# Row destinations kept as integers in the row table of a routed layer, and each block's column picked by GpSimd

### What is the reference?

```python
x2 = rmsnorm(hid, ln2_w).reshape(-1, h)
probs = jax.nn.softmax(x2 @ gate_w.T, axis=-1)
top_w, top_i = jax.lax.top_k(probs, TOPK)                # TOPK = 4
top_w = top_w / jnp.sum(top_w, axis=-1, keepdims=True)
wfull = jnp.sum(jax.nn.one_hot(top_i, E) * top_w[..., None], axis=1)
gu = jnp.einsum('th,eih->tei', x2, w1)                   # E = 16, I = 176
g, u = (gu[..., :I], gu[..., I:])
down = jnp.einsum('tei,ehi->teh', jax.nn.silu(g) * u, w2)
routed = jnp.einsum('te,teh->th', wfull, down)
return hid + (routed + shared).reshape(b, s, h)
```

### What does the change do?

The 16 columns of a row are now integers, and a cleared row carries a spare destination in them. VectorE no longer finds a block's destinations; GpSimd loads the expert of the block into a register, copies that column as the destinations, and then issues the store. SyncE frees an input buffer by a new semaphore e_dst in place of e_xl. The clearing is done by 24 DMAs from rows at another place, over 4,096 spare rows at the table's end where there were 128; ScalarE waits for it before it first writes that place.

```diff
--- before
+++ after
...
 YROWS = B * S * TOPK
-BIG = 1 << 14
-PADS = 3
-PAD = (E1 * RANKS + P) // P // PADS
+PADS = 4
+TAIL = 2 * E1
 MAGIC = 12582912.0
...
         wmag = arm[:, scores_at + 6144:scores_at + 8192]
-        xw = arm[:, probs_at + 2048:probs_at + 4096].rearrange("p (k c n) -> p k c n", k=4, c=C)
+        xw = arm[:, probs_at + 3072:probs_at + 4096].rearrange("p (k c n) -> p k c n", k=2, c=C)
...
         aT = arm[0:HALF, 3328:3840].bitcast(fp16).rearrange("p (r l n) -> p r l n", r=2, l=2)
-        hot = arm[:, 6912:7680].rearrange("p (j e) -> p j e", e=E1)
         tri16 = arm[:, 7680:7936].rearrange("p (a b) -> p a b", a=E1)
...
         PIECE = 4 * D
+        PAD_LOADS = E1 + TAIL // PADS
         PIECES = 4096 // PIECE
...
         eqk, krow = front[:, 2432:2560].rearrange("p (u k e) -> p u k e", u=2, k=TOPK), sb("krow", [P, 2, E1])
-        tables = [arm[:, 11776 + 48 * k:11776 + 48 * k + 48] for k in range(5)]
-        ejf, dstf, ejI, rbI, dstI = tables[0], tables[1], *(w.bitcast(i32) for w in tables[2:])
-        pcol, spare, tgy = sb("pcol", [P, 8]), sb("spare", [P, XB]), sb("tgy", [P, 1])
+        tables = [arm[:, 11776 + 48 * k:11776 + 48 * k + 48] for k in range(3)]
+        ejI, rbI, dstI = (w.bitcast(i32) for w in tables[:3])
+        pcol, tgy = sb("pcol", [P, 8]), sb("tgy", [P, 1])
         junk = sb("junk", [P, E1])
-        padrow = hid[:, 6:8, :].rearrange("p a n -> p (a n)")[:, 0:XROW]
-        xtab = nc.dram_tensor("xtab", (E1 * RANKS + P, XROW), f32, kind="Internal").ap()
-        ytab = nc.dram_tensor("ytab", (YROWS + XB * P, D), f32, kind="Internal").ap()
+        padrow = arm[:, probs_at:probs_at + 2 * PADS * XROW].rearrange("p (m n) -> p m n", m=2 * PADS)
+        xtab = nc.dram_tensor("xtab", (E1 * RANKS + TAIL * P, XROW), f32, kind="Internal").ap()
+        ytab = nc.dram_tensor("ytab", (YROWS + 2 * PADS * P, D), f32, kind="Internal").ap()
...
-        e_x2, e_w, e_row, e_made, e_act_side, e_pool_side, e_xt, e_xh, e_xl, e_out = (
-            sem("e_" + n) for n in "x2 w row made act_side pool_side xt xh xl out".split())
+        e_x2, e_w, e_row, e_made, e_dst, e_act_side, e_pool_side, e_xt, e_xh, e_xl, e_out = (
+            sem("e_" + n) for n in "x2 w row made dst act_side pool_side xt xh xl out".split())
         e_gu, e_th, e_act, e_at, e_ah, e_al, e_dn, e_yr, e_ys = (
...
             sp.wait_ge(pool_made, 5)
-            for n in range(PADS):
-                sp.dma_start(xtab[P * PAD * n:P * PAD * n + P * PAD, :].rearrange("(a p) n -> p a n", p=P),
-                             padrow[:, None, :].broadcast_to([P, PAD, XROW])).then_inc(ld["pad"], 16)
+            for e in range(E1):
+                sp.dma_start(xtab[RANKS * e:RANKS * e + RANKS, :].rearrange("(a p) n -> p a n", p=P),
+                             padrow[:, e % PADS, None, :].broadcast_to([P, RANKS // P, XROW])).then_inc(ld["pad"], 16)
+            for n in range(E1 * RANKS, E1 * RANKS + TAIL * P, PADS * P):
+                sp.dma_start(xtab[n:n + PADS * P, :].rearrange("(a p) n -> p a n", p=P),
+                             padrow[:, PADS:2 * PADS, :]).then_inc(ld["pad"], 16)
             for t in range(2, T):
...
                     sp.wait_ge(e_xt, r - XB + 1)
-                    sp.wait_ge(e_xl, r - XB + 2)
-                at = sp.value_load(rbI[0:1, r:r + 1], min_val=0, max_val=E1 * RANKS)
+                    sp.wait_ge(e_dst, r - XB + 1)
+                at = sp.value_load(rbI[0:1, r:r + 1], min_val=0, max_val=E1 * RANKS + TAIL * P - P)
                 sp.dma_start(xg[:, r % XB, :], xtab[bass.ds(at, P), :]).then_inc(ld_x[r % XB], 16)
...
             nc.gpsimd.memset(armK[:, 9216:10240], 0.0).then_inc(stage_zero, 1)
-            nc.gpsimd.memset(padrow, 0.0).then_inc(pool_made, 1)
-            nc.gpsimd.iota(spare[:, :], [[P, XB]], base=YROWS - BIG, channel_multiplier=1,
-                           allow_small_or_imprecise_dtypes=True).then_inc(pool_made, 1)
+            nc.gpsimd.memset(padrow[:, :, :], 0.0).then_inc(pool_made, 1)
+            pool.wait_ge(pool_made, 4)
+            nc.gpsimd.iota(padrow[:, :, D:XROW].bitcast(i32), [[P, 2 * PADS], [0, E1]], base=YROWS, channel_multiplier=1).then_inc(pool_made, 1)
             nc.gpsimd.iota(iota16[:, :], [[1, E1]], base=0, channel_multiplier=0,
...
             pool.wait_ge(pool_made, 9)
-            nc.gpsimd.iota(tok4[:, :], [[TOPK * P, T]], base=-BIG, channel_multiplier=TOPK,
+            nc.gpsimd.iota(tok4[:, :], [[TOPK * P, T]], base=0, channel_multiplier=TOPK,
                            allow_small_or_imprecise_dtypes=True).then_inc(pool_made, 1)
...
                 if b == 0:
-                    pool.wait_ge(ld["pad"], 16 * PADS)
+                    pool.wait_ge(ld["pad"], 16 * PAD_LOADS)
                 pool.wait_ge(e_row, b + 1)
...
                     dn_lo(DN_FIRST + r)
-
+                if r == 0:
+                    pool.wait_ge(e_made, 2)
+                why = "the plan clamps the expert of a block to 0..E1-1"
+                _, (e,) = nc.values_load_multi_w_load_instructions(
+                    ejI[0:1, r:r + 1], engines=(nc.gpsimd.engine,), min_val=0, max_val=E1 - 1,
+                    skip_runtime_bounds_check_because=why)
+                pool.wait_ge(ld_x[r % XB], 16 * (r // XB + 1))
+                nc.gpsimd.tensor_copy(dstI[:, r:r + 1],
+                                      xg[:, r % XB, D:XROW].bitcast(i32)[:, bass.ds(e, 1)]).then_inc(e_dst, 1)
+                pool.wait_ge(e_dst, r + 1)
                 pool.wait_ge(e_yr, r + 1)
...
                     dve.wait_ge(d_vo, VO["T", t // TB - 1, t % TB] + 1)
-                if t == T - TB:
-
-                    dve.wait_ge(ld["pad"], 16 * PADS)
                 step(ln_norm(("D", t), xs[:, t, :], hid[:, t, :]))
...
                     run(V.tensor_scalar(rbI[:, :], both[:, 0, :], float(P), None, ALU.mult))
-                    run(V.tensor_copy(ejf[:, :], both[:, 1, :]))
                     V.tensor_copy(ejI[:, :], both[:, 1, :]).then_inc(d_vofree, 1)
                     settle()
                     dve.wait_ge(d_vofree, n + 1)
                     V.tensor_copy(junk[:, 0:1], pcol[:, 3:4]).then_inc(e_made, 1)
-                    step(V.tensor_tensor(hot[:, :, :], iota16[:, None, :].broadcast_to([P, 48, E1]),
-                                         ejf[:, :, None].broadcast_to([P, 48, E1]), ALU.is_equal))
...
                 step(V.tensor_reduce(krow[:, :, :], eqk.rearrange("p u k e -> p u e k"), AX.X, ALU.add))
-                V.tensor_tensor(xrow[:, :, D:XROW], krow[:, :, :], tok4[:, two, None].broadcast_to([P, TB, E1]),
+                V.tensor_tensor(xrow[:, :, D:XROW].bitcast(i32), krow[:, :, :], tok4[:, two, None].broadcast_to([P, TB, E1]),
                                 ALU.add).then_inc(e_row, 1)
...
                 run(V.tensor_scalar(pcol[:, 4:5], pcol[:, 0:1], float(E1 - 1), None, ALU.min))
-                step(V.tensor_scalar(pcol[:, 3:4], pcol[:, 2:3], jcol[:, 0:1], float(E1 * RANKS // P), ALU.add, ALU.min))
+                step(V.tensor_scalar(pcol[:, 3:4], pcol[:, 2:3], jcol[:, 0:1], float(E1 * RANKS // P + TAIL - 1), ALU.add,
+                                     ALU.min))
                 run(V.tensor_scalar(dplan[:, 0, :], ident[:, 0:48], pcol[:, 3:4], None, ALU.mult))
...
-            def expert_rows(r):
-
-                dve.wait_ge(ld_x[r % XB], 16 * (r // XB + 1))
-                step(V.tensor_tensor_reduce(out=junk[:, :], in0=xg[:, r % XB, D:XROW], in1=hot[:, r, :], scale=1.0,
-                                            scalar=0.0, op0=ALU.mult, op1=ALU.add, accum_out=dstf[:, r:r + 1]))
-                run(V.tensor_scalar(dstI[:, r:r + 1], dstf[:, r:r + 1], spare[:, r % XB:r % XB + 1], float(BIG), ALU.min,
-                                    ALU.add))
-
             def expert_act(n):
...
                     expert_x_lo(UNITS[n + 2][1])
-                    expert_rows(UNITS[n + 2][1])
                 if n < UNITS_N:
...
                 act.wait_ge(c_pTp, T * t + n + 1)
+                if t == 0 and n == 0:
+                    act.wait_ge(ld["pad"], 16 * PAD_LOADS)
                 if t >= 1:
                     act.wait_ge(c_pv, XG * (t - 1) + n // 2 + 1)
                 copy(probT[:, 2 * n:2 * n + 2, :, :], bank[5][:, :], c_pTs)
```

### What did one profiled run look like?

The page is one execution under the profiler, slowest core; times in us unless marked ns, Lnnn a source line. Parts: engine busy times, 40 slices in busy tenths (PEclk is TensorE's granted clock), DMA queues, the critical chain, the costliest instruction groups (busy, mean ns, idle before and its releaser), DMA issues. The chain is left out here.

```text
span 843.6 us, 15797 instructions
## 1 busy us (share of the span) xinstructions
PE 670.0 (79%) x4872; PEld 502.6 (60%) x4885; DVE 658.4 (78%) x2148; ACT 446.6 (53%) x1098; POOL 169.9 (20%) x205
## 2 busy tenths in 40 slices
PE   0775776888876777577999998998999877899991
PEld 0343444565655655444887787787878655567770
DVE  7777888888887766367787888878787768988877
ACT  0332455556656766244565565555656663866652
POOL 8000000100000001000001013010201346654444
PEclk9897997999999999877999999999999989999996
DMA  9994000000110002320001002101211332344445
GB/s 347 352 351 145 2 0 7 1 8 7 33 74 7 7 1 101 134 90 1 2 11 29 26 26 81 37 26 32 73 38 40 100 96 87 91 124 134 135 144 200
DMA packets 44940, 67.60 MB, mean 80 GB/s; under 512 B 4604, under 2 KB 37212, under 8 KB 43836
## 3 DMA queue, kind: packets, MB, share of 16 engines
q1 hardware_dynamic: 39340, 54.83, 20.3%
q0 software_dynamic: 3792, 10.62, 3.5%
q10 hardware_dynamic: 1728, 1.14, 0.4%
HBM read 36.95 MB, written 29.63 MB: 79 GB/s over the span
## 5 line engine op out<-in xcount | busy, mean ns | idle before, releaser
L1361 ACT COPY arm<-bank 128x512 f32<-128x512 f32 (+6 forms) x145 | 87.1, 620 | 116.8 <-PE bank L1743 63.1
L591 POOL TENSOR_TENSOR rstd<-powin,nhalf 128x1 f32<-128x1 f32 x48 | 28.0, 589 | 476.7 <-DVE powin L663 407.8
L1964 PE MATMUL bank<-arm 128*128 128x256 f16 x768 | 98.9, 281 | 2.3 <-DVE arm L1048 2.3
L1964 PEld LDWEIGHTS bank<-arm 128*128 128x128 f16 x768 | 77.2, 101 | 20.6 <-issue 3.9
L1622 ACT ACTIVATE armW<-bank 128x512 f16<-128x512 f32 x64 | 38.2, 598 | 81.0 <-PE bank L1964 80.9
L2174 PE MATMUL bank<-arm 128*128 (+1 forms) x378 | 68.6, 319 | 1.4 <-issue 1.0
L1868 PE MATMUL bank<-arm 128*68 128x128 f32 x512 | 61.8, 274 | 2.8 <-ACT arm L1361 2.7
L1868 PEld LDWEIGHTS bank<-arm 128*68 128x68 f32 x512 | 57.5, 141 | 6.6 <-ACT arm L1361 4.6
L1437 ACT ACTIVATE arm<-arm,nmC 128x256 f32<-128x256 f32 x128 | 55.1, 499 | 11.2 <-DVE nmC L903 11.2
L1855 PE MATMUL bank<-ident,arm 128*128 128x128 f32 x256 | 40.9, 284 | 22.0 <-ACT arm L1361 21.7
L2108 PE MATMUL bank<-arm 128*128 128x256 f16 x384 | 52.8, 275 | 3.3 <-issue 3.0
(11 more groups left out here) (274 smaller groups left out, 1654.7 us busy)
## 6 DMA issues: line engine op xcount, KB each, us to landing
xtab<-hid SPq DMA_DIRECT2D x3, 5848.0 KB, 41.5
arm<-in_w_moe SPq DMA_DIRECT2D x25, 256.0 KB, 2.7
arm<-xtab SPq DMA_DIRECT2D x47, 136.0 KB, 2.1
arm<-ytab SPq DMA_DIRECT2D x3, 1024.0 KB, 6.9
arm<-in_kwT SPq DMA_DIRECT2D x1, 2048.0 KB, 8.0
arm<-in_qwT SPq DMA_DIRECT2D x1, 2048.0 KB, 8.1
arm<-in_vwT SPq DMA_DIRECT2D x1, 2048.0 KB, 7.8
arm<-in_owT SPq DMA_DIRECT2D x1, 1536.0 KB, 6.4
```

The source lines that it names most:

```text
L1361: A.copy(dst, src).then_inc(s, 1)
L1964: last = M(bank[g % 2][:, S * k:S * k + S], split_piece(kind, q)[:, w_, 512 * i + HD * at:512 * i + HD * at + HD], xT2[:, x_, i, S * b:S * ...
```

### How fast was the old version?

| | before |
|---|---|
| time, median of 3 runs | 852.92 us |
| time of the profiled execution | 845.46 us |
| its span | 843.6 us |
| granted TensorE clock, mean | 0.946 |
| TensorE busy | 670.0 us (79%) |
| VectorE busy | 658.4 us (78%) |
| ScalarE busy | 446.6 us (53%) |
| GpSimd busy | 169.9 us (20%) |
| DMA moved | 67.60 MB |

### Faster or slower?

Slower: a run takes 37.5% more time than it did.

| | before | after |
|---|---|---|
| time, median | 852.66 us (4 runs) | 1171.22 us (1170.03 to 1171.74, 4 runs) |
| time of the profiled execution | 845.46 us | 1171.74 us |
| its span | 843.6 us | 1169.9 us |
| granted TensorE clock, mean | 0.946 | 0.825 |
| TensorE busy | 670.0 us (79%) | 759.7 us (65%) |

The ratio of the runs on record is 1.3751, 95% interval 1.3711 to 1.3792; by the medians alone the changed kernel is 318.6 us slower. Executions of the old kernel fall into two groups without any change to it (of the seven measured beside the later runs three took 845.5 to 846.3 us and four 851.2 to 851.8), and its profile is of the quicker group, so a difference of a few us between the two profiles proves nothing. The loss sits in the routed blocks.

A forecast was written before the change was run, and what follows sets the result against it. TensorE was taken to set the pace, with an uncovered round trip in 42 blocks: 852.9 + 236 us idle = 1089, or 1173 at the lower clock; most blocks low gave 1149 us, range 1080 to 1205.

The forecast's parts named there:

- TensorE sets the pace; VectorE's lost work gains almost nothing: Routed stretch: TensorE busy 10.00 of 10 us, so removing roughly 0.5 us of hidden VectorE work per block gains almost nothing.
- The load waits for a copy behind the store of block r-5, and TensorE needs it directly behind that block's down product: Routed blocks 5 to 46: with four input buffers, an uncovered round trip opens in each of 42 blocks.
- The idle time: TensorE waiting between down product and next transpose: 5.4 us per block, 42 x 5.4 = 227 us, plus about 9.
- weight splits: GpSimd's splits in the chain of nine blocks, each taken as long as a store issue, 0.96 us: about 9 us.
- The 0.28 us between output and store: Round trip's step from the end of ScalarE's output to the store, taken as 0.28 us.
- The register load and the copy: GpSimd's steps in the round trip, without a price in any row, estimated at 0.9 us from SyncE's release to issue.
- TensorE's own part of a block: TensorE's matmuls in each routed block: two more us per block if they run at the lower clock level.
- 1089 us if TensorE kept the high clock: Whole kernel with the idle time but no clock loss: 852.9 + 236 = 1089 us.
- the 60: Part of the 84 us lower-clock cost in the routed blocks that was counted, expecting most blocks to run low.
- all-low sum of 1173: Whole kernel if every one of the 42 blocks ran at the lower clock, two more us each: 1173 us.
- the table's clearing: Larger clearing of the table early in the kernel, claimed to stay hidden; no size given.

### Why was the prediction right, and which of its terms were off?

**The main cause.** SyncE may refill an input buffer only when GpSimd has copied the destinations out of it, and GpSimd makes that copy behind the store of an earlier block. So each of the 42 blocks from 5 to 46 pays a round trip that nothing covers, and TensorE's clock falls while it waits. The transpose of block 4 starts at 732.1 us and that of block 46 at 1134.8 in the trace after, 9.6 us per block; before, the 47 blocks from 710.0 to 810.2 came 2.18 us apart. 42 x 7.4 = 311 us of the 318.6. With the copy alone moved ahead of the store, three blocks early, the kernel took 858.0 us against 851.2 before. With the order alone put into the old kernel, and VectorE still doing the work, it took 1144.7. So neither the integers, nor the pick itself, nor the larger clearing is the cause.

**"TensorE sets the pace; VectorE's lost work gains almost nothing" fits.** With the copy moved early and VectorE's work gone, the kernel is not faster than before: its ratio to the old one is 1.0115, interval 1.0059 to 1.0170, and TensorE is busy for 19.80 us of 20 from 760 to 780. No run took VectorE's work away and nothing else, so what that alone gains is not measured.

**"The load waits for a copy behind the store of block r-5, and TensorE needs it directly behind that block's down product" held.** With four buffers no iteration of TensorE lies between that down product and the transpose of block r. With six buffers two do, and the kernel took 878.7 us.

**The idle time, forecast as 5.4 us per block and 9 us for weight splits, 236 us in all, was 232.** From the end of a down product at 950.14 to 955.43 it is 5.29 us, the idle time that the profile gives to TensorE before the transpose, and 5.3 on average in the 34 blocks from 13 on. In blocks 5 to 12, eight and not nine, it is 6.5 on average, 9 us more in all, since a weight split (1.16 us) stands in the chain. Within it the terms were shared out otherwise. The 0.28 us between output and store was 0.76. The register load and the copy, priced at 0.9 from SyncE, showed only 0.19 between the store and the release, and the two come to 0.95 against 1.18 forecast. The old kernel with only the new order kept the 0.28, so the extra 0.48 comes with the pick. No run separated the register load from the further waits in it.

**TensorE's own part of a block is the term that was mis-sized.** The prediction gave 1089 us if TensorE kept the high clock and 1173 if every block ran at the lower level, 84 us more, and took 60 of these on the ground that most blocks would. In the trace every block from 5 on that is whole in it ran its six gate and up matmuls in 1.94 us, at the lower level, after gaps of 5.2 to 6.8 us; the mean granted clock was 0.66 from 750 to 800 us and 0.59 from 900 to 1100. TensorE's longer part of a block makes 311 - 232 = 79 us, 19 more than the 60. That, 4 us less of waiting, and 7.5 us from outside the 42 blocks that no term named make up the 22 us between the 1149 forecast and the 1171.2 measured. The result lies near the all-low sum of 1173 because small errors cancel there.

The 79 us are not all the clock's. With the gap filled by unused matmuls the same chain gave 1108.4 us, so the clock's share is about the 62.8 us between the two, 1.5 us per block and not 2.0. That it is near the 60 forecast is luck, since all blocks ran low where only most were counted. A block's own part on TensorE, from transpose to output, fell from 4.26 to 2.56 us with the gap filled, and not to the old kernel's 2.23: the gate and up products start 0.58 us behind the transpose, where it was 0.25. Over 42 blocks that is 14 us of overlap between products that the prediction had no term for. Why they start later behind a landing is not shown.

**Outside the 42 blocks.** The changed kernel reached its first routed transpose at 717.6 us, where the old one's profile has 710.0, and block 4 later still. Three things are seen. The first row load is issued at 707.0 instead of 703.9; but the old kernel with only the new order, its table and clearing untouched, has 707.2, so this is not shown to come from the change. TensorE then waits 4.43 us at 715.91 for VectorE, which was held up by one operation of 4.89 us (last section). And the load of block 4 stands behind a copy that waits for a weight split, and TensorE waits 4.08 us for it. As for the table's clearing, which moves 4.3 MB more and which the prediction called hidden: the first exponentials of the cross-attention start at 123.4 us instead of 119.6, but at 120.8 in the kernel with the early copy, which has the same clearing, and at 120.4 in the old kernel with only the new order, which has the old one. Its cost was not measured by itself; the kernel with the early copy, which has it, was 5 to 14 us slower than the old one in all.

### What carries over to other kernels?

A buffer is freed when its last reader's engine gets to it, not when the reader's work is short: put the reader's place in its engine's order, and what stands ahead of it, into the sum. Count the iterations between the instruction that frees a buffer and the one that needs it refilled; if the count is zero, the whole round trip of load and releases is paid every time, and either an earlier place for the small read (here 858.0 us for 1171.2) or two more buffers (878.7) takes nearly all of it away. If TensorE is left waiting by such a trip, price its work at the lower clock as well: here six matmuls took 1.94 us after gaps of 5 to 7 us, and 1.06 without them.

### What was not expected of the hardware?

Filling TensorE's idle time with 44 useless matmuls per block made the kernel 62.8 us faster: the granted clock was 1.00 from 900 to 920 us with them, and 0.59 from 900 to 1000 in the changed kernel without them.

In the changed kernel one small VectorE operation, whose median is 0.19 us, took 4.89 us while GpSimd worked without a pause, and TensorE then waited for what VectorE made behind it:

```profile
708.43 4.89 DVE L1218 SCALAR_TENSOR_TENSOR lg<-lg 128x32 f32<-128x32 f32 x1
...
709.05 2.28 POOL L589 TENSOR_TENSOR arm<-arm 88x512 f16<-88x512 f32 x2
...
711.28 1.29 POOL L577 TENSOR_TENSOR arm<-arm 128x256 f16<-128x256 f32 x2
...
712.53 1.39 POOL L583 TENSOR_TENSOR xs<-xs,hid 128x256 f32<-128x256 f32 x2
...
715.91 0.63 PE L2186 MATMUL bank<-ident,arm 128*88 128x128 f32 x2 [4.43 <-DVE arm L1293]
```

It ended at 713.32, just after the last of six GpSimd operations had started (713.21). It was not a single event: with the gap filled by unused matmuls, and the rest of the kernel the same, it took 4.92 us at the same place:

```profile
707.62 4.92 DVE L1218 SCALAR_TENSOR_TENSOR lg<-lg 128x32 f32<-128x32 f32 x1
```

The same operation took its usual time in the kernel before, where it ran at 705.2 and GpSimd was issuing scatters, and in the three other kernels measured (0.18 us); another VectorE operation there, 128x128, took 1.31 us beside GpSimd's, where it took 0.28 in the changed kernel without them. The Trainium skill, "SBUF — State Buffer", section "SBUF: two separate sides", says that a VectorE operation with two inputs in SBUF and a GpSimd operation that reads SBUF exclude each other for a whole instruction. The trace agrees in that VectorE's operation, which has two such inputs, did not end while five such GpSimd instructions ran one behind another. By the same section the one that starts first has its turn first. That is not what the records show: VectorE's starts at 708.43, beside the last scatter issue, 0.62 us before the first of the six at 709.05. No run here took one of the two away, so the cause is argued and not shown.
